# A new issue order on all five engines of a fused convolution and feed-forward kernel, with the first tile of x loaded ahead of the projection's weights

## What was changed

Nothing is computed otherwise: every engine's list holds the same calls as before, with the same buffers, transfers and semaphores, in another order. SyncE now loads x's tile 0 first, then the halo and half of `wl`, then tiles 1 and 2, the rest of `wl`, and the `wt` loads almost in a row; the clearing of the staging buffer moves from seventh place to behind tile 4, and the loads of tiles 5 to 12 stand earlier among the writes and reads of the staging buffer. On VectorE, ScalarE, GpSimd and TensorE the first layer's steps of the early tiles stand earlier, the ternary weights' steps are spread among them, and the second layer's steps follow.

```diff
--- before.py
+++ after.py
@@ -245,19 +245,19 @@
             sync.wait_ge(s_out, 2 * i + 2)
             sync.dma_start(out_d[i * 128:(i + 1) * 128, :], xs_t(i)).then_inc(s_od[i % 4], 16)
 
-        load_halo(); load_wl(0); load_wl(1); load_wl(2); load_wl(3); load_alpha(); load_x(0); clear_stage()
-        load_x(1); load_wt(0); load_x(2); load_wt(1); half_shift(0); load_wt(2); half_shift(1); load_x(3)
-        load_wt(3); half_shift(2); stage_write(0); load_x(4); load_bias(); stage_write(1); half_shift(3)
-        stage_read(0); load_x(5); stage_write(2); stage_read(1); half_shift(4); stage_read(2); load_x(6)
-        stage_write(3); half_shift(5); load_x(7); stage_read(3); stage_write(4); half_shift(6); load_x(8)
-        stage_read(4); half_shift(7); load_x(9); stage_write(5); half_shift(8); stage_read(5); load_x(10)
-        stage_write(6); store(0); stage_read(6); half_shift(9); stage_write(7); load_x(11); store(1)
-        half_shift(10); stage_read(7); load_x(12); stage_write(8); half_shift(11); stage_read(8)
-        stage_write(9); store(2); load_x(13); stage_read(9); half_shift(12); store(3); stage_write(10)
-        load_x(14); stage_read(10); store(4); stage_write(11); half_shift(13); stage_read(11); load_x(15)
-        store(5); stage_write(12); half_shift(14); stage_read(12); store(6); half_shift(15); stage_write(13)
-        store(7); stage_read(13); stage_write(14); stage_read(14); store(8); stage_write(15); store(9)
-        stage_read(15); store(10); store(11); store(12); store(13); store(14); store(15)
+        load_x(0); load_halo(); load_wl(0); load_wl(1); load_x(1); load_x(2); load_wl(2); load_wl(3)
+        load_wt(0); load_x(3); load_wt(1); load_wt(2); load_wt(3); load_x(4); clear_stage(); load_x(5)
+        load_x(6); stage_write(0); half_shift(0); load_x(7); stage_read(0); stage_write(1); load_x(8)
+        stage_write(2); load_x(9); load_alpha(); half_shift(1); stage_read(1); half_shift(2); load_x(10)
+        half_shift(3); stage_read(2); stage_write(3); load_x(11); load_bias(); stage_read(3); half_shift(4)
+        stage_write(4); load_x(12); half_shift(5); load_x(13); stage_read(4); half_shift(6); stage_write(5)
+        stage_read(5); half_shift(7); load_x(14); stage_write(6); half_shift(8); stage_write(7)
+        stage_read(6); stage_read(7); stage_write(8); stage_read(8); store(0); store(1); stage_write(9)
+        load_x(15); half_shift(9); stage_read(9); half_shift(10); stage_write(10); half_shift(11); store(2)
+        stage_read(10); half_shift(12); stage_write(11); store(3); store(4); stage_write(12); stage_read(11)
+        store(5); half_shift(13); half_shift(14); stage_read(12); stage_write(13); stage_write(14)
+        stage_read(13); store(6); stage_read(14); store(7); stage_write(15); stage_read(15); store(8)
+        half_shift(15); store(9); store(10); store(11); store(12); store(13); store(14); store(15)
         for q in range(4):
             sync.wait_ge(s_od[q], 16 * (NT // 4))
 
@@ -324,15 +324,15 @@
             gpsimd.tensor_scalar(nalpha[:], alphab[:], -1.0, None, ALU.mult)
             gpsimd.drain()
 
-        clear_bands(); ln1(0); negate_alpha(); ln1(1); ln1(2); ln1(3); weights_mul(0); weights_mul(1)
-        ln1(4); weights_mul(2); ln1(5); ln1(6); weights_mul(3); ln1(7); weights_mul(4); ln1(8); ln2(0)
-        bias_add(0); weights_mul(5); ln1(9); ln2(1); ln2(2); weights_mul(6); bias_add(1); ln1(10)
-        bias_add(2); weights_mul(7); ln1(11); ln2(3); bias_add(3); weights_mul(8); ln1(12); weights_mul(9)
...
+        ln1(0); ln1(1); ln1(2); ln1(3); clear_bands(); ln1(4); weights_mul(0); weights_mul(1); ln1(5)
+        ln1(6); weights_mul(2); ln1(7); weights_mul(3); ln1(8); ln1(9); negate_alpha(); ln2(0)
+        weights_mul(4); ln1(10); ln2(1); ln1(11); weights_mul(5); ln1(12); bias_add(0); weights_mul(6)
+        ln2(2); bias_add(1); weights_mul(7); bias_add(2); ln1(13); ln2(3); weights_mul(8); ln1(14)
...
         gpsimd.wait_ge(s_out, 2 * NT)
 
     @block.vector
@@ -429,33 +429,33 @@
             vector.scalar_tensor_tensor(wt_q, wtf(q), dlt[:, 0:1], wt_q,
                                         ALU.is_gt, ALU.min).then_inc(s_tern, 1)
 
-        stats1(0); aggr1(0); cast(0); cast(2); cast(4); cast(6); stats1(1); aggr1(1); stats1(2); aggr1(2)
-        abs_sum(0); stats1(3); row_max(0); aggr1(3); less_max(0); row_sums(0); abs_sum(2); reciprocals(0)
-        row_max(1); less_max(1); abs_sum(4); row_sums(1); reciprocals(1); stats1(4); row_max(2); aggr1(4)
-        less_max(2); row_sums(2); abs_sum(6); reciprocals(2); abs_total(); delta(); stats1(5); ternary(0)
-        aggr1(5); ternary(1); row_max(3); ternary(2); less_max(3); stats1(6); row_sums(3); aggr1(6)
-        reciprocals(3); ternary(3); ternary(4); residual(0); row_max(4); ternary(5); less_max(4); stats1(7)
-        row_sums(4); aggr1(7); reciprocals(4); stats2(0); stats1(8); residual(1); aggr1(8); aggr2(0)
-        row_max(5); ternary(6); less_max(5); ternary(7); residual(2); row_sums(5); stats1(9); reciprocals(5)
-        aggr1(9); row_max(6); stats2(1); less_max(6); aggr2(1); out_half(0, 0); stats2(2); row_sums(6)
...
+        stats1(0); aggr1(0); stats1(1); aggr1(1); cast(0); stats1(2); stats1(3); cast(2); cast(4); aggr1(2)
+        cast(6); row_max(0); aggr1(3); less_max(0); stats1(4); abs_sum(0); aggr1(4); row_max(1); less_max(1)
+        row_sums(0); abs_sum(2); reciprocals(0); row_sums(1); row_max(2); reciprocals(1); less_max(2)
+        abs_sum(4); abs_sum(6); stats1(5); abs_total(); aggr1(5); row_sums(2); row_max(3); delta()
+        less_max(3); stats1(6); row_sums(3); aggr1(6); ternary(0); stats1(7); reciprocals(2); ternary(1)
+        aggr1(7); ternary(2); stats1(8); row_max(4); reciprocals(3); aggr1(8); stats1(9); less_max(4)
+        ternary(3); residual(0); aggr1(9); row_max(5); ternary(4); stats2(0); less_max(5); aggr2(0)
+        stats1(10); stats1(11); row_sums(4); ternary(5); row_max(6); reciprocals(4); stats1(12); residual(1)
+        aggr1(10); stats2(1); less_max(6); row_sums(5); aggr2(1); ternary(6); reciprocals(5); aggr1(11)
...
 
     @block.scalar
     def _(scalar):
@@ -526,23 +526,23 @@
             scalar.activation(wtern[:, q * C:(q + 1) * C], wtf(q), ACT.Sign,
                               bias=dlt[:, 0:1]).then_inc(s_sg, 1)
 
-        cast(1); cast(3); norm_halo(); cast(5); cast(7); norm1(0); evac_t1(0); norm1(1); abs_sum(1)
-        evac_t1(1); exps(0); norm1(2); abs_sum(3); evac_t1(2); exps(1); abs_sum(5); exps(2); norm1(3)
-        abs_sum(7); evac_t1(3); sign(0); sign(1); sign(2); sign(3); norm1(4); evac_band(0, 0); exps(3)
-        evac_t1(4); evac_band(0, 1); sign(4); norm1(5); sign(5); evac_t1(5); evac_band(1, 0); sign(6)
-        exps(4); evac_band(1, 1); sign(7); norm1(6); evac_band(2, 0); evac_t1(6); evac_band(2, 1); norm1(7)
-        exps(5); norm2(0); evac_t2(0); evac_t1(7); evac_band(3, 0); norm1(8); exps(6); evac_band(3, 1)
...
+        cast(1); norm1(0); cast(3); evac_t1(0); cast(5); cast(7); norm1(1); evac_t1(1); exps(0); norm1(2)
+        evac_t1(2); exps(1); abs_sum(1); norm1(3); abs_sum(3); evac_t1(3); abs_sum(5); abs_sum(7); exps(2)
+        norm_halo(); norm1(4); exps(3); sign(0); sign(1); evac_t1(4); sign(2); norm1(5); sign(3)
+        evac_band(0, 0); norm1(6); evac_band(0, 1); evac_t1(5); sign(4); sign(5); exps(4); evac_t1(6)
+        evac_band(1, 0); norm1(7); evac_band(1, 1); norm1(8); norm2(0); evac_band(2, 0); exps(5); evac_t1(7)
+        evac_band(2, 1); evac_t1(8); evac_t2(0); sign(6); sign(7); evac_band(3, 0); exps(6); norm2(1)
...
 
     @block.tensor
     def _(tensor):
@@ -628,31 +628,31 @@
             tensor.matmul(ps_ff[0][:, 0:1], onesf[:], absp[:, 8:9], start=True, stop=True).then_inc(s_tot, 1)
 
         transposes1(0); project(0); transposes1(1); project(1); transposes1(2); project(2); transposes1(3)
-        abs_across(); project(3); band_transposes(0, 0); transposes1(4); band_transposes(0, 1); project(4)
-        aggregate(0); band_transposes(1, 0); transposes1(5); band_transposes(1, 1); project(5); aggregate(1)
-        band_transposes(2, 0); transposes1(6); band_transposes(2, 1); aggregate(2); project(6)
-        transposes2(0); transposes1(7); band_transposes(3, 0); feed_forward(0, 0); feed_forward(0, 1)
-        band_transposes(3, 1); project(7); aggregate(3); transposes1(8); transposes2(1)
-        band_transposes(4, 0); feed_forward(1, 0); transposes2(2); band_transposes(4, 1); project(8)
-        transposes1(9); feed_forward(1, 1); aggregate(4); band_transposes(5, 0); project(9); transposes1(10)
...
+        project(3); abs_across(); transposes1(4); project(4); band_transposes(0, 0); band_transposes(0, 1)
+        transposes1(5); aggregate(0); project(5); transposes1(6); band_transposes(1, 0)
+        band_transposes(1, 1); project(6); band_transposes(2, 0); transposes2(0); transposes1(7)
+        aggregate(1); band_transposes(2, 1); transposes1(8); band_transposes(3, 0); aggregate(2); project(7)
```

(100 more changed lines are left out.)

## The computation

```python
x = x + attn(layernorm(x), w_lin)
x = x + ffn(layernorm(x), weight, alpha, bias)

def attn(x, w_lin):                  # H, K, P = 16, 31, 30
    w = softmax(einsum('btc,fc->btf', x, w_lin).reshape(B, T, H, K))
    # out[t] = sum over k of w[t, h, k] * x[t + k - P], for each head
    ...
def ffn(input, weight, alpha, bias):
    delta = 0.7 * mean(abs(weight))
    w_ternary = where(weight > delta, 1, where(weight < -delta, -1, 0))
    return einsum('bsd,od->bso', input, w_ternary * alpha) + bias
```

## Where the time went without the edit

| | before |
|---|---|
| time, median of 3 runs (range) | 189.76 us (189.57 to 189.82) |
| the profiled execution's own time | 190.97 us |
| its span on the slowest core | 189.3 us (cores 183.3 to 189.3) |
| TensorE (PE) busy | 139.8 us, 74% |
| VectorE (DVE) busy | 137.6 us, 73% |
| ScalarE (ACT) busy | 125.2 us, 66% |
| GpSimd (POOL) busy | 107.0 us, 57% |
| DMA queue's share of 16 engines | 59.0%, 34.52 MB |

### One profiled run, no edit

One profiled execution on the slowest core, in us unless ns is written; L12 is line 12 of the kernel. 1 busy time (PEld: TensorE's weight loads), 2 busy tenths in 40 slices (PEclk: granted clock), 3 DMA queues, 4 the chain that ended last, 5 costly groups with the idle time before them and its releaser, 6 DMA issues.

```text
span 189.3 us, 4517 instructions; the slowest of 8 cores (183.3 to 189.3 us)
## 1 busy us (share of the span) xinstructions
PE 139.8 (74%) x1410; PEld 83.1 (44%) x1410; DVE 137.6 (73%) x229; ACT 125.2 (66%) x134; POOL 107.0 (57%) x159
## 2 busy tenths in 40 slices
PE   0000287508385759998879799999999999999991
PEld 0000142204253545564546466566567566665440
DVE  2123456887968999979877998998889996676441
ACT  0460458558687886697985798497979888765420
POOL 7500403232544266869866488628489899966640
PEclk9999999975559966999999999999999999999999
DMA  5959999965456548338458679657441525322243
GB/s 121 226 187 361 301 294 287 334 236 140 167 122 176 177 98 227 120 84 265 105 136 283 189 238 287 212 165 254 121 150 55 197 66 202 99 114 111 111 185 152
DMA packets 14506, 34.81 MB, mean 184 GB/s; under 512 B 2610, under 2 KB 5170, under 8 KB 13970
## 3 DMA queue, kind: packets, MB, share of 16 engines
q1 hardware_dynamic: 14482, 34.52, 59.0%
HBM read 19.46 MB, written 10.98 MB: 161 GB/s over the span
## 4 chain that ended last, share of the span: by engine, by line
PE 46%; DMA 17%; ACT 9%; issue 9%; DVE 6%; SPq 5%; POOLq 4%; POOL 2%; DVEq 0%; ACTq 0%
PE ps_ff L620 23%; DMA xs<-x 13%; PE ps_wp L569 8%; PE ps_bt L581 6%; PE ps_pa L597 3%; PE ps_t L557 3%; ACT xn L467 3%; PE ps_t L607 3%; DMA stage<-wn 3%; POOLq L282 2%; ACT xnT L474 2%; POOLq L284 2%; DMA bn<-stage 2%; ACT wtern L526 2%; ACT bts L489 2%
## 5 line engine op out<-in xcount | busy, mean ns | idle before, releaser
L620 PE MATMUL ps_ff<-wtern,xn2T 128*128 128x512 bf16 x256 | 59.7, 379 | 1.5 <-ACT xn2T L502 1.4
L316 POOL TENSOR_TENSOR xs<-xs,biasb 128x1024 f32<-128x1024 f32 x16 | 37.8, 2365 | 12.8 <-ACT xn L495 12.8
L569 PE MATMUL ps_wp<-wlb,xnT 128*128 128x496 bf16 x128 | 37.0, 443 | 5.6 <-ACT xnT L474 5.6
L557 PE MATMUL ps_t<-ident,xn 128*128 128x128 bf16 x128 | 12.0, 248 | 32.9 <-ACT xn L467 32.9
L489 ACT COPY bts<-ps_bt 128x1024 bf16<-128x1024 bf16 x32 | 32.2, 1008 | 4.7 <-PE ps_bt L581 4.7
L620 PEld LDWEIGHTS ps_ff<-wtern,xn2T 128*128 128x128 bf16 x256 | 23.9, 98 | 25.9 <-issue 1.8
L403 DVE TENSOR_TENSOR xs<-ps_ff,xs 128x512 f32<-128x512 f32 x32 | 21.7, 683 | 13.7 <-PE ps_ff L620 13.7
L467 ACT ACTIVATE xn<-xs,nm,rs 128x1024 bf16<-128x1024 f32 x16 | 19.9, 1242 | 17.8 <-POOL nm L285 17.6
L306 POOL TENSOR_TENSOR wn<-ex,recs 128x496 bf16<-128x496 f32 x16 | 19.9, 1241 | 12.6 <-DVE recs L398 9.4
L581 PE MATMUL ps_bt<-ident,bn 128*128 128x128 bf16 x256 | 23.1, 237 | 3.3 <-ACT bts L489 3.3
L557 PEld LDWEIGHTS ps_t<-ident,xn 128*128 128x128 bf16 x128 | 9.7, 112 | 36.0 <-issue 35.3
(11 more groups left out here) (46 smaller groups left out, 197.8 us busy)
## 6 DMA issues: line engine op xcount, KB each, us to landing
xs<-x SPq DMA_DIRECT2D x16, 512.0 KB, 5.3
out<-xs SPq DMA_DIRECT2D x16, 512.0 KB, 3.2
xs<-wt SPq DMA_DIRECT2D x4, 1024.0 KB, 14.1
bn<-stage SPq DMA_DIRECT2D x64, 64.0 KB, 2.2
xhs<-xn SPq DMA_DIRECT2D x31, 128.0 KB, 2.8
wlf<-wl SPq DMA_DIRECT2D x4, 496.0 KB, 7.7
stage<-wn SPq DMA_DIRECT2D x16, 124.0 KB, 2.6
stage<-zero SPq DMA_DIRECT2D x1, 544.0 KB
```

Of the source, the lines that this page charges most:

```text
L316: gpsimd.tensor_tensor(xs_t(i), xs_t(i), biasb[:], ALU.add).then_inc(s_ba, 1)
L557: mm = tensor.transpose(ps_t1[:, cc * 128:(cc + 1) * 128], src[:, cc * 128:(cc + 1) * 128], ident[:])
L569: mm = tensor.matmul(ps_wp[:, 0:F], xnT[:, o + cc * 128:o + (cc + 1) * 128], wlb[:, cc * F:(cc + 1) * F], start=(cc == 0), stop=(cc == NC8 ...
L620: mm = tensor.matmul(ps_ff[hf][:], xn2T[:, o + cc * 128:o + (cc + 1) * 128], wtern[:, cc * C + 512 * hf:cc * C + 512 * hf + 512], start=(c ...
```

## On the chip

Change in run time: -3.9%.

| | before | after |
|---|---|---|
| median | 189.79 us | 182.84 us |
| ratio, 95% interval | | 0.9606 [0.9524, 0.9688] |
| profiled execution's own time | 190.97 us | 183.03 us |
| its span on the slowest core (all cores) | 189.3 us (183.3 to 189.3) | 181.4 us (178.1 to 181.4) |

A forecast was written before the change was run, and what follows sets the result against it. No engine was taken as full until about 105 us, TensorE from then on; of 8 us won at the front about 5 reach that point: 189.8 - 5.3 = 184.5 us, between 180.5 and 188.5.

The forecast's parts named there:

- The start: Front of the kernel: with x's tile 0 loaded first, the first projection ends near 19 us instead of 27.7, some 8 sooner.
- The second layer's weights: Second set of weights, loaded in a row behind the first: lands near 34 us, ternary weights about 7 us sooner.
- The first band: First band's read, behind the clearing and three more tiles: near 45 us, only some 2 us sooner.
- How the lead gets to the end: From the front to the end: about 5 of 8 us reach TensorE's full stretch, whose fixed work carries them on.
- VectorE giving back no gap: In 60 to 80 us VectorE is nearly full (18.96 of 20 us), so it gives back no gap there.
- the same in any order: Second half: TensorE works 29.86 of 30 us between 130 and 160 us, so its cost doesn't depend on order.
- 5 of 8: Of 8 us won at the front, about 5 reach the point where TensorE fills up; 5.3 us taken off the total.
- The way to the other side: Clearing and stage writes queue behind 9 MB of loads, bands come 3 us later, TensorE idles: 192 us; slower 0.13.

## Review

### Why the prediction was right, and which step of it was not

The forecast was 184.5 us, range 180.5 to 188.5, faster with a chance of 0.82; measured were 182.84 us, a ratio of 0.9606 [0.9524, 0.9688].

**The main cause.** The new front starts the first projection 8.3 us sooner, and the new order behind it spends this lead on later tiles. It takes both. With the new order only for the calls up to 45 us the kernel took 190.65 us (1.0077 of before), with the new order only behind 45 us 190.81 us (1.0095), with both 182.84 us. With the new order kept up to 80 us and the old one behind, it took 185.32 us (0.9774). Both halves carry a wait that the joining of two orders made on SyncE: with the new order in front, tile 1's band is read from 51.37 us instead of 46.52; with the old one in front, SyncE stands in the loads of four tiles from 44.93 to 54.81 us. So these two halves gain nothing; that no half could isn't shown.

**The start: right.** The prediction put the last of the projection's weights near 17 us and the end of the first projection near 19, instead of 27.66. Measured: the last weights are cast from 18.44 us on, and the projection ends at 19.99. It worked with the bytes in front of the projection and the rates of the old trace. What it didn't say is that x's place matters apart from the bytes: with the weights put back in front of x's tile 0, and nothing else changed, the first projection ended at 24.47 us and the kernel took 185.96 us (0.9821).

**The second layer's weights: right, a little optimistic.** Forecast were 34 us for their arrival and 7 us sooner for the ternary weights. VectorE began its last two sums of them at 32.3 us, and the threshold was set at 38.30 us instead of 44.10, 5.8 sooner.

**The first band: right.** Forecast was a gain of only about 2 us, as the clearing and three more tiles stand in front of it. Its read was issued at 40.16 us instead of 43.32, 3.2 us sooner. Its transposes began at 46.79 us instead of 47.92, 1.1 us sooner, behind tile 4's projection, which now stands ahead of them in TensorE's list.

**How the lead gets to the end: this step failed.** The prediction said that about 5 of the 8 us reach the point where TensorE fills up, VectorE giving back no gap, and that TensorE's fixed work carries them on, "the same in any order". The last part holds once TensorE is nearly full: in 130:160 it works 29.74 of 30 us, before 29.86, and with the old order from 80 us on the kernel keeps a lead of 5.4 us from tile 8's output to the end. But ahead of that the order decides whether the lead is kept, and the prediction's sum has no term for it. With the old order from 45 us on, behind the new front, the lead was gone at 60 us: TensorE stood 6.82 us at the band of tile 1, which its list puts ahead of tile 5's transposes; ScalarE and VectorE idled 7.38 and 7.12 us behind it. Moving just tile 5's transposes and projection ahead of that band gave 191.81 us (1.0128): the wait came back as 5.49 us for VectorE and 7.50 us of ScalarE at the same band. The band comes by way of a buffer in HBM, and the new front doesn't bring its read forward: it was issued at 46.52 us before, at 49.65 after, and at 51.37 with the old order from 45 us on, where a part of the hold thus comes from the joining of the two orders. The new lists do later tiles' work meanwhile, and in the kernel after TensorE doesn't wait for that late read: by 65 us VectorE has read 12 tiles of x instead of 7, and tile 8's transposes are copied out at 65.8 us instead of 83.9, while the first output comes 5 us later than before. That the total came out right is in part luck: the same reasoning would have given the kernel with only the new front the same time, and that one gained nothing.

**The size: the term "5 of 8" measured 7 to 7.5.** Almost the whole lead arrives (6.95 us by the medians, 7.5 by the ratio), as TensorE, with tiles prepared ahead, is full from about 82 us instead of 105: 24.64 of 25 us in 80:105 against 22.11, 2.5 us less idle there after 3.4 us less ahead of 40 us. Some of that depends on the order behind 80 us: with the old one there TensorE worked 22.96 of these 25 us, and the kernel took 185.32 us.

**The way to the other side: came in part, and was made up for.** It was feared that the clearing and the staging writes queue behind 9 MB of loads and the bands come 3 us later, which would end at 192 us. The queueing came. SyncE waited 5.4 us for the clearing to land (its waits between 20 and 64 us in the kernel after):

```profile
SPq L225 <- DMA stage<-zero: 5.4, 1, 5.4
```

The first staging write was thereby issued at 36.90 us, before at 34.04, though its data were ready at 31.4. But the first band's read still came 3.2 us sooner, since it no longer stands behind tile 3's half shift, which SyncE issued at 42.06 us in the kernel before. Tile 1's read did come 3.1 us later; TensorE had other tiles' work by then. What such queueing can cost was seen with alpha's 0.5 KB issued at 10.10 us behind 8,768 KB of loads: GpSimd, which needed them before tile 0, went on at 34.05 us and the kernel took 206.44 us.

What isn't settled is the share of each engine's list. That all three compute lists have to look past the band together is shown only in so far as TensorE's two calls alone gained nothing. What the old lists lose when SyncE reads tile 1's band as early as before wasn't run either.

### What to carry to other kernels

A head start at the front of a pipeline can be lost at the next step that it doesn't bring forward: see which step the lists stand at next, and whether each list has work of other tiles ahead of it. A reordering has to be judged as a set, since half of it, early or late, can be slightly slower than none (here 1.0077 and 1.0095 for the halves, 0.9606 for the whole). When two orders are joined for an experiment, look at what piles up at the junction, on the list of transfers above all. Put in front of a load queue what has the longest chain of small steps behind it, not what is largest, and keep tiny loads that something early waits for ahead of the large ones.

### What the runs showed of the hardware that was not expected

After 14 loads and the clearing's first transfer, issued without a wait between them, the issue of the clearing's second, small transfer (64 bytes) took far longer than usual on SyncE (timeline of the kernel after):

```profile
10.12 9.27 SPq L206 DMA_DIRECT2D stage<-zero  x1
```

In the five experiments that begin with these 14 loads the same issue took 7.83 to 9.17 us; in the kernel before, with seven loads ahead of the clearing, 0.61 us. The loads of x's tiles 5 and 6 stood behind it until 19.43 us. That delay cost nothing that the runs show, as VectorE read tile 5 only at 39.1 us.
